# Six state inputs of a selective scan: product on GpSimd from a ScalarE copy, instead of on VectorE

### Which function is being tuned?

```python
dt = softplus(einsum('blhr,dr->blhd', dt_x, Wdt) + bdt)
A = -exp(A_log)
def step(h, inp):
    dt_t, B_t, C_t, x_t = inp
    A_bar = exp(dt_t[..., None] * A[None, :, None, :])
    h = A_bar * h + (dt_t * x_t)[..., None] * B_t[:, :, None, :]
    y_t = einsum('bhdn,bhn->bhd', h, C_t)
    return (h, y_t)
...
return y @ Wout.T + bout
```

### Which lines change?

In states 30, 33, 36, 39, 42 and 45 ScalarE copies `PB` into `hb[t % 4]`, GpSimd multiplies that by `u` in place, and VectorE's scan waits for GpSimd. TensorE may write the next B into `PB` once the copy is made. The two new stages stand in the plan behind the addition of state t - 2. All other states are as before; `upto` only counts semaphores.

```diff
@@ -41,6 +41,8 @@
 }
 PACE = "22222222222222222222222212222110233212222132132211121222121211221121023211310222223212222132122222321222222213221222220322321311"
 BETWEEN = "10200111021111111221121011111111112020101111111121111111111100001001001020000"
+COPIED = range(30, 48, 3)
+ON_POOL = COPIED
 NTH_OF = {LEAD: 0, LEAD + BLOCKS[0]: 1}
 
 SENDS = {3: 1, 5: 2, 7: 3}
...
@@ -372,6 +374,10 @@
             go(("m", t - 1), ("sum", t - 1))
         if t + 1 < B * NS:
             go(("spread_b", t + 1))
+            if t + 1 in COPIED:
+                go(("copy_b", t + 1))
+            if t + 1 in ON_POOL:
+                go(("bx_pool", t + 1))
         halves(int(PACE[t]))
         if at[0] == 2 * limit[0]:
             half()
...
@@ -578,6 +585,9 @@
         if r < 2:
             return 2 + r, 1
         return (r - 2 * B + 6, 1) if r >= 2 * B - 2 else (r % 2, r // 2)
+
+    def upto(states, t):
+        return sum(s <= t for s in states)
 
     def sums_to(t):
         return t // NS * (NS - 1) + t % NS
...
@@ -792,8 +802,10 @@
             b, n = divmod(t, NS)
             if n % HALF == 0:
                 pe.wait_ge(packed[n // HALF], 64 * (b + 1))
-            if t >= 1:
-                pe.wait_ge(bx_made, t)
+            if t - 1 in COPIED:
+                pe.wait_ge(b_copied, upto(COPIED, t - 1))
+            elif t >= 1:
+                pe.wait_ge(bx_made, t - upto(ON_POOL, t - 1))
             spread(n, n // SET, PB, b_done)
 
         def spread_c(t):
...
@@ -1016,6 +1028,13 @@
                 elif t >= 8:
                     act.wait_ge(z_made, (t - 8) // 2 + 1)
                 act.activation(abar[:, t % AST, :], dt[b % 2][:, :], ACT.Exp, scale=aneg[:, n:n + 1]).then_inc(abar_made, 1)
+
+        def copy_b(t):
+            act.wait_ge(b_done, t + 1)
+            if t >= HST:
+                act.wait_ge(m_made, t - HST + 1)
+                act.wait_ge(y_sum, max(1, sums_to(t - HST)))
+            act.activation(hb[t % HST][:, :], PB[:, :], ACT.Identity).then_inc(b_copied, 1)
 
         def gate(p):
             act.wait_ge(gap_made, p + 1)
...
@@ -1169,6 +1190,12 @@
                     yt[i][:, k, c, :], None, yg_row[o][:, :],
                     bass.IndirectOffsetOnAxis(ap=yslot[layer][:, p, at:at + 1], axis=0)).then_inc(yt_in[i], 16)
 
+        def state_in(t):
+            b = t // NS
+            pool.wait_ge(u_made, b + 1)
+            pool.wait_ge(b_copied, upto(COPIED, t))
+            pool.tensor_tensor(hb[t % HST][:, :], u[b % 2][:, :], hb[t % HST][:, :], ALU.mult).then_inc(bx_pool, 1)
+
         def sum_state(t):
             b, n = divmod(t, NS)
             if n == 0:
...
@@ -1479,14 +1508,23 @@
 
         def state_in(t):
             b = t // NS
+            if t in ON_POOL:
+                return
+            dve.wait_ge(u_made, b + 1)
+            if t in COPIED:
+                dve.wait_ge(b_copied, upto(COPIED, t))
+                dve.tensor_tensor(hb[t % HST][:, :], u[b % 2][:, :], hb[t % HST][:, :], ALU.mult).then_inc(bx_made, 1)
+                return
             dve.wait_ge(b_done, t + 1)
-            dve.wait_ge(u_made, b + 1)
             if t > HST:
                 dve.wait_ge(y_sum, sums_to(t - HST))
             dve.tensor_tensor(hb[t % HST][:, :], u[b % 2][:, :], PB[:, :], ALU.mult).then_inc(bx_made, 1)
 
         def state_scan(t):
-            dve.wait_ge(bx_made, t + 1)
+            if t in ON_POOL:
+                dve.wait_ge(bx_pool, upto(ON_POOL, t))
+            else:
+                dve.wait_ge(bx_made, t + 1 - upto(ON_POOL, t))
             dve.wait_ge(abar_made, t + 1)
             dve.tensor_tensor_scan(hb[t % HST][:, :], abar[:, t % AST, :], hb[t % HST][:, :], 0.0,
                                    ALU.mult, ALU.add).then_inc(scan_made, 1)
```

More of the change, by code:

```diff
@@ L544, in run @@
         sem("b_done"), sem("c_done"), sem("bx_made"), sem("scan_made"), sem("m_made"), sem("y_sum"))
+    b_copied, bx_pool = sem("b_copied"), sem("bx_pool")
     dve_own, act_own = sem("dve_own"), sem("act_own")
@@ L1109, in _ @@
                 gate(*a)
+            elif stage == "copy_b":
+                copy_b(*a)
             elif stage == "project":
@@ L1197, in _ @@
                 gather(*a)
+            elif stage == "bx_pool":
+                state_in(*a)
             elif stage == "sum":
```

### Where does the old version spend its time?

The page is one execution under the profiler, slowest core; times in us unless marked ns, Lnnn a source line. Parts: engine busy times, 40 slices in busy tenths (PEclk is TensorE's granted clock), DMA queues, the critical chain, the costliest instruction groups (busy, mean ns, idle before and its releaser), DMA issues.

```text
span 897.8 us, 13572 instructions
## 1 busy us (share of the span) xinstructions
PE 664.6 (74%) x3700; PEld 543.2 (61%) x3700; DVE 638.7 (71%) x1411; ACT 461.9 (51%) x982; POOL 471.7 (53%) x405
## 2 busy tenths in 40 slices
PE   3898995896899998556634799997789897834211
PEld 2887895785788987433321488885678686711101
DVE  4562642356768765779999798788546876999895
ACT  1645442555686664454531765647466857545112
POOL 2374454240032467557857526757136535778861
PEclk9999998797899999675555798899999998955555
DMA  5234664564577651133204755665756675523112
GB/s 160 94 118 146 188 215 158 192 186 133 179 227 209 191 183 39 38 90 93 71 24 123 219 153 160 185 203 157 233 173 198 199 236 167 157 59 100 50 41 59
DMA packets 87874, 130.27 MB, mean 145 GB/s; under 512 B 12532, under 2 KB 63605, under 8 KB 87798
## 3 DMA queue, kind: packets, MB, share of 16 engines
q1 hardware_dynamic: 54786, 95.03, 35.6%
q0 software_dynamic: 8192, 16.79, 6.2%
q10 hardware_dynamic: 24820, 17.58, 6.1%
HBM read 83.21 MB, written 29.36 MB: 125 GB/s over the span
## 4 chain that ended last, share of the span: by engine, by line
PE 40%; POOL 17%; issue 15%; DVE 14%; ACT 7%; DMA 3%; SPq 3%; ACTq 0%; DVEq 0%; POOLq 0%
PE PH L757 14%; PE PY L767 13%; POOL rows_in L1146 7%; POOL xin L1168 4%; POOL y L1179 3%; PE GX L682 2%; DVE hb L1491 2%; PE PB L789 2%; ACT abar L1018 2%; DVE hb L1486 2%; PE PC L789 2%; PE GM L786 1%; DVE hb L1501 1%; DMA bc<-hl 1%; DVE z L1410 1%
## 5 line engine op out<-in xcount | busy, mean ns | idle before, releaser
L1179 POOL TENSOR_TENSOR y<-y,hb 128x512 f32<-128x512 f32 x120 | 154.4, 1287 | 202.0 <-DVE hb L1501 199.8
L938 ACT ACTIVATE hid<-PH,wst 128x256 f32<-128x256 f32 x368 | 152.9, 471 | 138.5 <-PE PH L757 136.6
L757 PE MATMUL PH<-xgT,wst 128*128 128x256 f32 x736 | 186.2, 399 | 18.9 <-ACT xgT L924 16.5
L767 PE MATMUL PY<-wst,hid 128*128 128x128 f32 x1472 | 184.9, 280 | 5.1 <-DVE yb L1400 5.1
L767 PEld LDWEIGHTS PY<-wst,hid 128*128 128x128 f32 x1472 | 180.7, 197 | 12.4 <-issue 6.1
L1146 POOL DMA_INDIRECT rows_in<-xr,slot x128 | 135.5, 1059 | 87.6 <-issue 68.5
L1491 DVE TENSOR_TENSOR_SCAN hb<-abar,hb 128x512 f32<-128x512 f32 x128 | 168.7, 1318 | 0.6
L757 PEld LDWEIGHTS PH<-xgT,wst 128*128 128x128 f32 x736 | 142.0, 200 | 42.2 <-issue 23.7
L789 PE MATMUL PB<-bc,pick 128*128 128x512 f32 x128 | 82.8, 647 | 89.5 <-DVE hb L1486 83.1
L1168 POOL DMA_INDIRECT xin<-rows_out,yslot x96 | 111.8, 1165 | 48.2 <-issue 39.9
L1400 DVE TENSOR_TENSOR yb<-PY,wst 128x256 f32<-128x256 f32 x92 | 38.9, 422 | 117.1 <-PE PY L767 116.5
(11 more groups left out here) (197 smaller groups left out, 996.5 us busy)
## 6 DMA issues: line engine op xcount, KB each, us to landing
wst<-in_ew SPq DMA_DIRECT2D x92, 578.0 KB, 4.1
bc<-hl SPq DMA_DIRECT2D x128, 128.0 KB, 2.7
xg<-rows_in SPq DMA_DIRECT2D x92, 128.0 KB, 3.1
rows_out<-yb ACTq DMA_DIRECT2D x92, 128.0 KB
rows_in<-zero SPq DMA_DIRECT2D x36, 128.0 KB, 5.9
rows_in<-xr,slot POOLq DMA_INDIRECT x128
xres<-in_x ACTq DMA_DIRECT2D x8, 256.0 KB, 3.9
x<-xres ACTq DMA_DIRECT2D x8, 256.0 KB, 2.8
```

The costliest lines, as they stand in the source:

```text
L757: last = pe.matmul(PH[h][:, i * BLOCK:(i + 1) * BLOCK], w_first(w, 2 * h + i), x, start=True, stop=True)
L767: last = pe.matmul(PY[:, j * P:(j + 1) * P], hid[m % 2][c][:, j * P:(j + 1) * P], w_second(w, c), start=c == 0, stop=c == C - 1)
L938: last = act.activation(hid[m % 2][c][:, :], PH[h][:, i * BLOCK:(i + 1) * BLOCK], ACT.Relu if layer0(m) or m not in ORD else ACT.Gelu, bia ...
L1179: pool.tensor_tensor(y[b % 2][:, :], y[b % 2][:, :], hb[t % HST][:, :], ALU.add).then_inc(y_sum, 1)
```

### How fast was the old version?

| | |
|---|---|
| Median of 3 runs | 904.06 us |
| Profiled execution | 899.58 us, span 897.8 us, clock 0.834 |
| TensorE matmul / VectorE / ScalarE / GpSimd busy | 664.6 / 638.7 / 461.9 / 471.7 us |
| `state_in` products, L1486 | 64 + 64, 681 and 678 ns each |
| scans, L1491 | 128, 1318 ns each |
| products with C, L1501 | 120, 662 ns each |
| additions on GpSimd, L1179 | 120, 1287 ns each; 202.0 us idle before them, 199.8 of it waiting for L1501 |

### Faster or slower?

The kernel now needs 1.7% more time.

The changed kernel takes 917.41 us, the median of 4 runs (914.71 to 920.47), against 902.84 us of 4 runs of the kernel before (901.21 to 905.88): 14.6 us more, a ratio of 1.0169 with a 95% interval of 1.0133 to 1.0205. The profiled execution took 916.95 us, its span is 915.2 us. (The fourth run of the kernel before, 901.62 us, brought its median from the 904.06 us of three runs to 902.84.)

What follows compares the result with a forecast made beforehand. The prediction took VectorE, busy 19.73 of 20 us between 425 and 445 us, as the bound. It summed 8.9 + 2.5 - 4.1 - 1.6 = 5.7 and about 1 us of short waits to plus 7, 911 us (902.5 to 918, 8 in 10).

Steps and rivals of the forecast that it cites:

- direction and mechanism: Whole kernel: slower, plus 7 us, because the scan now waits for GpSimd's in-order queue; slower by over 0.5% given 0.70.
- GpSimd is no idle engine, and late: 425 to 445 us: GpSimd busy 16.16 of 20 us; state 40's addition began 8.7 us after its input, behind gathers.
- The push of earlier products: GpSimd's queue up to state 42: earlier moved products delay it by 1 to 4 us more, 2.5 used in the sum.
- What was given back: VectorE, six changed states: 4.1 us of products and the earlier 1.6 us wait come off the lateness.
- the 11.4 us by which state 42 would be late: Scan of state 42: 8.9 us late behind GpSimd's addition and product, plus 2.5 us for earlier products.
- short waits elsewhere: Scans of the other changed states: short waits for GpSimd add about 1 us in all.
- the stated range: Whole kernel: 902.5 to 918 us in 8 cases of 10, around a forecast of 911 us.
- ScalarE has room for the copies: 425 to 445 us: ScalarE has 9.78 us of work in 20 us, so it can take the six added copies.
- the loss reaches the end: After the changed states: TensorE has little to do and second-layer blocks wait for routing, so nearly all of plus 7 us arrives.

### Why the prediction had the direction and mechanism right and the size half

**What it cost and why.** The kernel went from 902.84 to 917.41 us, by 14.6 us. The main cause is that the scan of a state now waits for GpSimd, which works in order and stood behind its gathers: VectorE waited 20.7 us for five of the six products. With the 32 gathers of that stretch taken away from GpSimd, the same change cost 4.3 us (903.07 against 898.77 us) and not 14.6, and 1.95 us in place of 12.2 between the scans of state 28, the second before the first changed one, and of state 46, the first after the last, so about 10 us come from the queue of gathers. The waits themselves are no measure of the cost: 10.8 of their 20.7 us were still there without the gathers. With the change in state 42 alone, behind such a queue, the kernel took 910.37 us against 904.27; in state 45 alone, with no gathers in front, 903.02.

**That GpSimd is no idle engine, and late (right).** The prediction read from the stretch of 425 to 445 us that GpSimd was busy 16.16 of 20 us, and from the gap between a C product that ended at 436.93 and an addition that began at 445.67 us that it was 8.7 us behind. The trace after bears that out where it counts: GpSimd began the addition in front of the product 4.3, 5.0 and 4.5 us behind its input in states 36, 39 and 42, less than 8.7 because VectorE, which makes the input, was late by then itself. Before, four buffers in `hb` turned 8.7 us of lag into one wait of 1.63 us; a direct dependency turned it into waits of 2.84, 3.91 and 5.78 us. In states 33 and 45 GpSimd was not late (0.2 and 0.1 us); the 2.39 us that state 33 waited are addition and product in series, and were the same with the gathers taken away. With an extra product on GpSimd in the six places, for which nobody waited, the kernel took 907.41 against 904.05 us: nearly the same work without the dependency cost about 4 us.

**The push of earlier products (too small).** The prediction let them delay GpSimd by 1 to 4 us at state 42 and used 2.5. The addition in front of that product began at 450.79 us and not 445.67, 5.1 us later. From 400 us on GpSimd had, up to that addition, no wait for VectorE for them to fall into, so three products of 1.27 us at states 33, 36 and 39 came in whole, 3.8 us; the executions differ by 0.4 us to begin with, and the small product for `rstd` in the queue took 1.88 us instead of 1.04.

**What was given back (the step that failed).** The prediction took the six products' 4.1 us, and the wait of 1.6 us at state 44, off the 11.4 us by which state 42 would be late. But that lateness was worked out from the times of GpSimd, which from 400 us on waited for nothing that VectorE made. When the scan waits for GpSimd, whatever VectorE saved ahead of it only makes its wait longer. Five of the six products stood ahead of or at that wait. At state 42 the scan was 13.35 us late, at state 46 it was 12.24 us late: 1.1 us given back, against 4.1 + 1.6 forecast. The 1.63 us wait at state 44 did go, and that scan won 2.5 us, but state 43 lost 0.7 us (the cast `idxf` took 0.86 us in place of 0.17) and state 45 lost 0.75 us where it should have won 0.6. For state 46 the forecast comes to 6.7 us (11.4 less 5.7, and 1 for short waits elsewhere) and 12.2 were measured: 4.6 of the difference are what was not given back, 2 the push that was too small, and the 1 us for short waits, which the long one contains, goes off. That the direction came out right is the mechanism's doing; that 917.41 us lies inside the stated range is the width of the range.

**Whether ScalarE has room for the copies (right for the change, wrong alone).** In the changed kernel the copies took 0.6 us each and, in the five states where the scan waited, had ended 2 to 5 us before the product began. With VectorE making the products from the copies, though, the kernel took 907.3 us against 904.05, and VectorE waited 10.2 us for them: ScalarE was busy about half of the stretch that the prediction read (9.78 of 20 us), but its copy, too, comes when its queue comes to it. Three of VectorE's products also grew there, from 0.68 to 2.42, 2.07 and 1.31 us, beside GpSimd's additions. How the 3.3 us divide between the two stays open.

**That the loss reaches the end (right).** The 12.2 us stood unchanged (12.3) at state 57 and were 14.1 at state 95, and the medians differ by 14.6 us. The prediction gave TensorE's idle time and the later routing as the reason; no run tests that. Why the end is some 2 us worse than state 46 stays open. The spans of the two profiled executions differ by 17.4 us, but 2.7 us of that lie between the scans of states 95 and 96, which are either 8.8 or about 11.5 us apart, the latter also in a kernel without the change.

**What GpSimd's product costs with no gathers in front (not in the prediction).** 4.3 us of the change remain without the gathers, with 1.95 us of them between states 28 and 46; the intervals of the two ratios overlap (0.9921 to 0.9985 and 0.9976 to 1.0044), so the 4.3 is rough. Part is the series of copy, addition and product (2.39 us of wait at state 33, 1.67 at state 42), part is VectorE's instructions that grow beside GpSimd's product. With the change in state 45 alone the latter undid the saving: the routing's product `sl`, now all beside GpSimd's addition, grew from 0.73 to 1.32 us and the cast `slot`, beside GpSimd's product, from 0.17 to 0.80, 1.2 us for 0.68 us saved. The Trainium skill says in GPSIMD Engine Reference, under Key points, that GpSimd shares its SBUF interfaces with VectorE and contends with VectorE's instructions in a 2-port mode or with two SBUF inputs. The traces agree for two SBUF inputs: `sl` reads two tiles in SBUF, the products that read `PB` or `PC` in PSUM kept their 0.65 to 0.69 us, and the product with B grew from 0.68 to 2.42 us when it read its operand from the copy in SBUF beside a GpSimd addition. `slot` has one input; whether it ran in a 2-port mode, no trace shows. The same page says under Engine selection that VectorE is the choice for an elementwise product on a tile, with GpSimd about half as fast on two inputs; here it is 1.27 against 0.68 us.

### What carries over to other kernels?

Before a step moves to another engine, read not how busy that engine is but what stands in its queue at that point, and how late it is: the time from an input's end to the start of the work that uses it. A lag that buffers hide becomes a wait as soon as something on the critical engine depends on it directly. And where a new wait sets the time by the other engine, and that engine is itself late, savings ahead of the wait on the waiting engine are worth nothing; only those behind it count. Here 5.7 us were forecast to come back and 1.1 did.

### What did the runs show of the hardware that was not expected?

- GpSimd's elementwise work makes some of VectorE's instructions longer. An addition of two 128x512 tiles in SBUF (`z<-z,sy`) took 0.68 us alone and 2.50 us when it began 0.3 us after a GpSimd addition with another GpSimd product behind it; it ended 0.55 us after the second of them. Small ones suffer as well: a cast of 128x16 went from 0.17 to 0.80 us. The multiplications with an operand in PSUM stayed between 0.65 and 0.69 us; the same multiplication with both operands in SBUF took up to 2.42 us. A scan beside a GpSimd addition of 128x512 grew too (2.30 us at 376.06 us in the changed kernel, where most take 1.21).
- Adding 6.2 us of work to GpSimd that nothing waits for (six products of 1.04 us) cost the kernel 0.4% (0.1 to 0.8%), through those longer instructions, with the one wait for GpSimd unchanged at 1.6 us.
- GpSimd's indirect DMA of 128 rows holds its queue 0.94 to 1.97 us, and in places another 2.1 to 2.6 us pass in front of one in which no waited-for event shows in the trace (449.81 us in the changed kernel). What it is, no run here tells.
